# A graph layer in one program: one common order of VectorE, ScalarE and TensorE within a step, smaller chunks of nodes at the end, and a fourth buffer for gathered rows

### Which function is being tuned?

```python
msg  = relu(x[src] + edge_attr @ We.T + be)               # 206250 x 128
aggr = segment_sum(msg, dst, 6250)
h = (1 + eps) * x + aggr
h = relu(batch_norm(h @ W1.T + b1)) @ W2.T + b2
h = relu(layer_norm(h) * ln_g + ln_b + x)
x2 = layernorm(x + h)
y  = segment_sum((x2 @ W)[src], dst) + x2 @ W_self
out = layernorm(x2 + y)
```

### What does the change do?

`XB` goes from 3 to 4, so there is a fourth buffer for gathered rows. The chunks become nine of 4 tiles, five of 2 and three of 1. Two stages to a position hold from 16 groups before the end, not four, and a chunk starts no earlier than position 1 of such a step. The loops of ACT, DVE and PE are put into a new order. On DVE finished runs are now added first, then come the stages of position 0, the additions of the group's rows, and only then `sums` of the group before. On PE `total` moves from the head of the step to a place after `project(g + 1, 0)`, the stages move between the quads, and the blocks of a step are spread over four places, not three. The transposes of the next group wait for `halves`, not for `sums`; `total` in return waits until both transposes of the next group have been copied out. On ACT a quad is evacuated between the two copies of transposes, and the relus come later.

```diff
--- before.py
+++ after.py
@@ -22,7 +22,7 @@
 WW = 512
 EPS = 1e-5
 
-XB = 3
+XB = 4
 NX = 6
 WIN_AFTER = 3
 IDX = 8
@@ -65,7 +65,7 @@
         self.CG += self.CG % 2
         self.SL = -(-N // SLAB)
         full = self.TB - 1
-        sizes = [4] * 11 + [3, 1, 1]
+        sizes = [4] * 9 + [2] * 5 + [1] * 3
         assert sum(sizes) == self.TB
         self.chunks = []
         t = 0
@@ -95,7 +95,7 @@
         self.cg_step = [g for g in range(self.G) for _ in self.cgs[g]]
 
     def ticks(self, g):
-        return 2 if g >= self.G - 4 else 1
+        return 2 if g >= self.G - 16 else 1
 
     def nodes_at(self):
 
@@ -110,7 +110,7 @@
         slots = [(g, p) for g in range(self.G + 60) for p in range(POS) for _ in range(self.ticks(g))]
         nxt = 0
         for c in range(self.C):
-            while slots[nxt][0] < self.done[c] + 1:
+            while slots[nxt] < (self.done[c] + 1, int(self.ticks(self.done[c] + 1) > 1)):
                 nxt += 1
             steps = []
             for k in range(self.STAGES):
@@ -901,19 +901,19 @@
                 some(0)
                 if g + 1 < G:
                     attributes(g + 1, 0)
+                some(1)
                 for c, k in plan.due.get((g, 0), []):
                     stage(0, c, k)
-                some(1)
+                if g + 1 < G:
+                    attributes(g + 1, 1)
+                some(2)
                 if g < G:
                     relu(g, 0)
-                if g + 1 < G:
-                    attributes(g + 1, 1)
+                some(3)
+                for c, k in plan.due.get((g, 1), []):
+                    stage(0, c, k)
                 if g < G:
                     relu(g, 1)
-                some(2)
-                for c, k in plan.due.get((g, 1), []):
-                    stage(0, c, k)
-                some(3)
                 for c, k in plan.due.get((g, 2), []):
                     stage(0, c, k)
                 if g == 4:
@@ -1308,16 +1308,16 @@
             shift()
             marks = [0]
             for g in range(STEPS):
+                for r in adds_in.get(g, []):
+                    run_add(r)
+                for c, k in plan.due.get((g, 0), []):
+                    stage(0, c, k)
+                if g < G:
+                    adds(g)
                 if g >= 1 and g - 1 < G:
                     if (g - 1) % 8 == 0:
                         registers(g - 1)
                     sums(g - 1, bases_now[g - 1])
-                if g < G:
-                    adds(g)
-                for c, k in plan.due.get((g, 0), []):
-                    stage(0, c, k)
-                for r in adds_in.get(g, []):
-                    run_add(r)
                 if g + 1 < G:
                     one_hot(g + 1)
                 ahead = plan.cgs[g + 1] if g + 1 < G else []
@@ -1450,7 +1450,7 @@
                 if 2 * g + h:
                     pe.wait_ge(s_eaT, 2 * g + h)
                 if g >= 2 and h == 0:
-                    pe.wait_ge(s_acc, g - 1)
+                    pe.wait_ge(s_half, g - 1)
                 for j in range(JH):
                     ins = nc.tensor.transpose(psT[:, j * P:(j + 1) * P], ea_sb[b][:, h * JH + j, :], ident[:, :])
                 ins.then_inc(s_T, 1)
@@ -1480,6 +1480,7 @@
 
             def total(g):
                 pe.wait_ge(s_half, g + 1)
+                pe.wait_ge(s_eaT, min(2 * g + 6, 2 * G))
                 if g == 0:
                     pe.wait_ge(s_fold, 1)
                 nc.tensor.matmul(psA[:, 0:W], half_sums[g % 2][:, :], fold[:, :], start=True, stop=True).then_inc(s_tot, 1)
@@ -1603,38 +1604,40 @@
                 quads = [(cg, q) for cg in cgs for q in range(4)]
                 cut = len(quads) // 4
                 todo = plan.blocks.get(g, [])
-                third = -(-len(todo) // 3)
+                part_ = -(-len(todo) // 4)
 
                 def counts_(k):
                     for cg, q in quads[k * cut:(k + 1) * cut]:
                         count(cg, q)
 
                 def denses(k):
-                    for r, u, i in todo[k * third:(k + 1) * third]:
+                    for r, u, i in todo[k * part_:(k + 1) * part_]:
                         dense(r, u, i)
 
                 counts_(0)
-                if 1 <= g <= G:
-                    total(g - 1)
                 denses(0)
-                counts_(1)
                 if g + 1 < G:
                     transposes(g + 1, 0)
+                counts_(1)
                 for c, k in plan.due.get((g, 0), []):
                     stage(0, c, k)
-                counts_(2)
                 denses(1)
                 if g + 1 < G:
                     transposes(g + 1, 1)
+                counts_(2)
+                denses(2)
+                if g + 1 < G:
                     project(g + 1, 0)
+                if 1 <= g <= G:
+                    total(g - 1)
+                counts_(3)
                 for c, k in plan.due.get((g, 1), []):
                     stage(0, c, k)
-                counts_(3)
                 if g + 1 < G:
                     project(g + 1, 1)
                 for c, k in plan.due.get((g, 2), []):
                     stage(0, c, k)
-                denses(2)
+                denses(3)
                 if g < G:
                     segments(g)
                 if g == 4:
```

### Where does the old version spend its time?

One profiled execution on the slowest core, in us unless ns is written; L12 is line 12 of the kernel. 1 busy time (PEld: TensorE's weight loads), 2 busy tenths in 40 slices (PEclk: granted clock), 3 DMA queues, 4 the chain that ended last, 5 costly groups with the idle time before them and its releaser, 6 DMA issues.

```text
span 2183.3 us, 38671 instructions
## 1 busy us (share of the span) xinstructions
PE 1737.4 (80%) x14351; PEld 1341.1 (61%) x14351; DVE 1241.9 (57%) x1894; ACT 939.0 (43%) x2083; POOL 1558.1 (71%) x1642
## 2 busy tenths in 40 slices
PE   5577777788788878878868878899978878568877
PEld 4466666667666666766656656666656656456644
DVE  6576876766786686776676676342233232232355
ACT  2265555456555545545545545332222222232223
POOL 6777777777777777767667767777777777777730
PEclk9799999899989999989989999999999999879998
DMA  7545565456655565566646746677647656436656
GB/s 222 171 154 191 180 191 181 154 177 204 190 178 191 181 194 190 190 187 203 210 155 203 218 158 215 187 212 214 192 146 210 190 175 176 128 107 181 193 157 150
DMA packets 343697, 398.78 MB, mean 183 GB/s; under 512 B 113390, under 2 KB 277738, under 8 KB 342866
## 3 DMA queue, kind: packets, MB, share of 16 engines
q1 hardware_dynamic: 274834, 208.46, 32.0%
q0 software_dynamic: 52544, 108.57, 18.6%
q10 hardware_dynamic: 16128, 79.21, 9.4%
HBM read 306.54 MB, written 89.55 MB: 181 GB/s over the span
## 4 chain that ended last, share of the span: by engine, by line
POOL 21%; PE 14%; issue 9%; DVE 4%; ACT 2%; DMA 1%; DVEq 0%; POOLq 0%; ACTq 0%
POOL xg L719 21%; PE psD L1586 4%; PE psC L1521 3%; PE psM L1465 2%; PE psT L1477 2%; PE psT L1455 1%; PE psC L1586 1%; DVE xg L1182 1%; DVE lr L1202 1%; ACT cb_r L833 1%; ACT eaT L803 1%; DVE lr L1200 0%; DMA xg<-x_plus_be,src_all 0%; ACT xg L814 0%; PE psT L1485 0%
## 5 line engine op out<-in xcount | busy, mean ns | idle before, releaser
L719 POOL DMA_INDIRECT xg<-x_plus_be,src_all x1568 | 1490.7, 951 | 516.2 <-issue 469.9
L1465 PE MATMUL psM<-WeT,eaT 128*128 128x128 f32 x3232 | 470.6, 296 | 90.3 <-DVE xg L1182 84.7
L1521 PE MATMUL psC<-lr 128*128 128x196 f16 x3136 | 373.5, 257 | 163.0 <-ACT cb_r L833 130.1
L1465 PEld LDWEIGHTS psM<-WeT,eaT 128*128 128x128 f32 x3232 | 431.8, 209 | 105.9 <-issue 98.1
L803 ACT COPY eaT<-psT 128x512 f32<-128x512 f32 x404 | 235.7, 583 | 563.0 <-PE psT L1455 559.7
L1521 PEld LDWEIGHTS psC<-lr 128*128 128x128 f16 x3136 | 262.9, 101 | 251.8 <-issue 129.8
L1182 DVE TENSOR_TENSOR xg<-psM,xg 128x512 f32<-128x512 f32 x404 | 259.7, 685 | 272.0 <-DMA xg<-x_plus_be,src_all 271.1
L833 ACT CAST cb_r<-psC 128x392 f16<-128x392 f32 x784 | 349.0, 490 | 66.2 <-PE psC L1521 65.4
L1202 DVE TENSOR_TENSOR lr<-psI,keyd 128x3136 f16<-128x3136 f16 x196 | 349.2, 1782 | 0.0
L1169 DVE TENSOR_TENSOR acc<-acc,psT 128x64 f32 x202 | 44.4, 220 | 499.0 <-PE psT L1485 481.4
L1455 PE MATMUL psT<-ident,ea 128*128 128x128 f32 x1616 | 264.8, 289 | 78.5 <-DVE acc L1169 45.4
(11 more groups left out here) (166 smaller groups left out, 812.9 us busy)
## 6 DMA issues: line engine op xcount, KB each, us to landing
ea<-in_edge_attr SPq DMA_DIRECT2D x202, 512.0 KB
counts<-cb_r ACTq DMA_DIRECT2D x98, 784.0 KB
pn<-counts SPq DMA_DIRECT2D x132, 512.0 KB
xg<-x_plus_be,src_all POOLq DMA_INDIRECT x1568
pn<-counts SPq DMA_DIRECT2D x12, 384.0 KB
pn<-in_x SPq DMA_DIRECT2D x2, 1536.0 KB, 13.3
x_plus_be<-pn SPq DMA_DIRECT2D x2, 1536.0 KB
pn<-counts SPq DMA_DIRECT2D x12, 256.0 KB
```

The lines of the kernel that those rows point to most:

```text
L719: pool.indirect_dma_start(rows_[:, j, :], None, table, bass.IndirectOffsetOnAxis(ap=index[:, j:j + 1], axis=0)).then_inc(signal, 16)
L1465: ins = nc.tensor.matmul(psM[h][:, j * D:(j + 1) * D], eaT[h][:, j, :], WeT[:, :], start=True, stop=True)
L1521: ins = nc.tensor.matmul(psC[q % 2][:, i * KEYS:(i + 1) * KEYS], Lh[b][:, m, :], Rh[b][:, m, :], start=t == 0, stop=t == TW - 1)
```

### How long did it take before?

| | us |
|---|---|
| median of 3 runs | 2183.18 (2182.62 to 2192.62) |
| the profiled execution, its own time | 2184.99 |
| its span in the trace | 2183.3 |
| POOL busy | 1558.1 (71%) |
| PE busy | 1737.4 (80%) |
| DVE busy | 1241.9 (57%) |
| ACT busy | 939.0 (43%) |

### What happened to the run time?

Faster: a run takes 2.6% less time than it did.

The changed kernel took 2130.76 us (median of 4 runs, 2129.54 to 2131.10), the kernel before 2186.05 us beside it (2182.62 to 2192.62). The ratio is 0.9743, with a 95% interval of 0.9716 to 0.9769. The forecast was 2128 us. In this version the lines from L1480 on stand one further down: `total` is L1486, a quad's matmuls L1522, a dense matmul L1587. One dense block is three matmuls.

A forecast was written before the change was run, and what follows sets the result against it. POOL's gathers set a floor of 9.99 us a group, other engines bound the middle stretch, and an end path follows. Gains of 35 us (loop) and 20.7 (end) sum to 55.7, giving 2128 us, range 2117 to 2155.

The forecast's parts named there:

- the stretch: Middle of the loop, 47 groups: a group takes 10.84 us, 0.85 over POOL's pace, and should take 10.0.
- dense matmuls waiting for `pn<-counts`: PE's dense matmuls waiting for loaded pieces of counts: named as a sign that the prediction is wrong.
- alone it is worth one group, 9.99 us: Gather loop: a fourth buffer only lets POOL run one group further ahead; lower bound 10 us, upper 37.9.
- if half of these 77 us goes: PE's stops mid-loop, 32 us for finished runs and 45 for evacuations: halving them gives 10.0 us a group.
- The ring: Loop dependence of DVE's `sums` and `adds` with PE's `project` and `total`: 8.4 us a group, bounds 8.0 and 10.7.
- 5 us gained: Last gather to last `segments`: distance falls from 10.7 to 5.5 us, as the last steps hold fewer blocks.
- (a): Loop: only the fourth buffer counts, groups stay at 10.8 us; 2152 us, chance 0.16 with what lies between.
- (b): End: it shortens little, as the chain of 18 stages sets it at 22 us; 2139 us, chance 0.08.
- (c): Loads become the bound from step 158, some 11 us a step, 26 us lost; 2154 us, chance 0.04.
- (e): All of it and more: no wait of POOL left and a shorter last path; 2118 us or less, chance 0.07.
- (d): Loop: slower, the ring closes above POOL's pace; at 10.8 us it gives 2204 us; chance 0.07.
- (f): Stops return elsewhere in the same size and moved blocks push the last gather back; about 2180 us, chance 0.04.

The follow-up runs named there:

- the run with two moved lines: Kernel before with only run_add moved to the head of VectorE's step, ahead of sums and the messages' additions; ratio 0.9859 to the kernel before.
- after: The changed kernel with the whole change, against the kernel before: 2130.76 us, ratio 0.9743.
- the loads go first: Changed kernel with SyncE issuing a step's pieces ahead of a node chunk's x rows; ratio 0.9745 to the kernel before.
- LAST 1: Changed kernel with pieces loaded ahead of x rows, and only the last node chunk left for the final slabs, not two; ratio 0.9750 to the kernel before.
- the otherwise changed kernel: Changed kernel with run_add put behind the messages' additions, ahead of the first node stage; ratio 0.9828 to the kernel before.

### Why the prediction came out as it did

| term | predicted gain, us | measured in the two profiled runs |
|---|---|---|
| last gather (the loop) | 35 | 41.2 (2099.85 to 2058.70) |
| last gather to last segments | 5 | -0.3 (11.8 to 12.05) |
| segments to first block of the last tiles | 15.7 | 14.4 (30.6 to 16.2) |
| last slabs | 0 | -1.2 (41.0 to 42.2) |
| sum | 55.7 | 54.1 |

**What bounds the kernel** was read rightly. POOL's pace of 9.99 us is the floor, and with its waits for `segments` gone the loop ends where that pace puts it. One reading there was loose: the 40 us that POOL lost in the stretch were set against its waits with issue in them, 40.8 us; net they are 35.1. The loop's term was 6 us too small: I left 3 us of waits and none was left, and the first 48 gathers took 49.1 instead of 52.0 us in this execution. That is no effect of the change: in the other kernels they took 48.2 to 52.3 us, small chunks or not.

**The sum** came nearer than its terms. The loop gave 6.2 us more than forecast and the end 7.8 less, so the 1.6 us between 55.7 and 54.1 are luck. After the last gather 70.5 us follow, not 63. And the prediction had named dense matmuls waiting for `pn<-counts` as a sign that it is wrong: one such wait came, and it lies in the term that failed.

**Fourth place.** The forecast that "alone it is worth one group, 9.99 us" was right in size (12.9) and in that the groups keep their pace. That the place is needed beside the orders was not.

**New orders.** The stretch came to 10.10 us a group against the 10.0 forecast, but the step "if half of these 77 us goes" was wrong in what it counted. It was the 32 us of stops for finished runs that held the groups. The 45 us of stops for evacuations were all but slack: they stand unchanged in the run with two moved lines, at 10.19 us a group, and in after they only change their releaser (38.6 us for one-hots). The clock made up for the missing part: 21.3 us of stops taken away also took 11.5 us off PE's busy time. The earlier trace rows pointed at this, and the working gave it no number.

**The ring.** It closes below POOL's pace, as forecast: POOL waits nowhere, so the upper bound of 10.7 us is excluded (its terms, 8.4, 1.2 and 1.0, add up to 10.6). The 8.4 us themselves show in no row. VectorE's waits for `total` grew by 37.6 us and cost nothing.

**The end.** The failed step is "5 us gained" from the last gather to the last `segments`. The distance of 5.5 us was right for what PE has to do, 5.6 us once the loads go first. But the small chunks put the x rows of the last chunk at the head of SyncE's queue in a step whose pieces PE needed at once. In the kernel before such a load stood as long, up to 13.0 us:

```profile
SPq L610 <- DVE pn L1271: 21.6, 2, 13.0
```

Neither there nor in after with the old chunks did a dense matmul wait for a piece near the end. The working had costed the pieces by their bytes and rows and had not asked what they are queued behind. The 15 us of the next step were 16.2: 3.6 us to the end of `sums`, 11.5 for the stages from L1242 to L1294, 1.0 to the first block. Instead of 21 dense matmuls after the last gather there are 30: the three blocks of the last group's own step come behind it too.

**Smaller pieces** cost next to nothing in bandwidth. The DMA share between 1600 and 1800 us is 0.65 as before:

```profile
1600.00:1800.00 200.00, 176.53 (x1275) 124.27 (x1273) 64.87 (x148) 58.30 (x119) 151.22 (x161) 0.96 0.65 188
```

Queue 1 moved the same bytes in 38,352 more packets, for 16 x (0.336 x 2129.2 - 0.320 x 2183.3) = 268 us of engine time, 7 ns a packet, 17 us on each of 16 engines over the span. The shares are rounded, so the 268 us are good to some 30. The Trainium skill (DMA: Bandwidth & Descriptors, Specifications) gives 512 bytes as the least for line rate. The 2154 us that the prediction set beside it did not come: the queue's share rose from 32.0 to 33.6% only.

**Last slabs.** They got 1.2 us longer. The first six matmuls take 2.65 us where they took 1.47. Before, blocks stood in front of them and kept PE at work; now PE waits there for the last chunk's stages. The granted clock was 0.52 from 2086.95 to 2089.50 us, so nearly all at the lower level, where it was 1.00 from 2142.26 to 2143.60 us before. That explains the size. With LAST 1, where blocks stand in front again, the clock is 1.00 just ahead of the slabs and three matmuls take 0.81 us; but that kernel differs in more.

**Rivals.** (a) fell with the stretch at 10.10 us; it had the fourth place as the part that counts in the loop, and it is run_add. (b) fell: the chain took 11.5 us. (c) showed as one wait of 6.0 us for a piece, from the queue's order and not from the share. Of (e) one half came, no wait of POOL is left, but the last path is not shorter. (d) and (f) fell.

### What carries over to other kernels?

Of several stops of a busy engine only some cost time, and their lengths don't tell which: here 32.0 us of them cost 31 us and 45.0 us next to nothing, and why the latter were slack no run shows. Remove one kind at a time to learn it. Work that frees a bank for another engine did better here ahead of work on gathered rows. A new place in a step must be followed down SyncE's queue as well: a load that waits for a computation holds up every load behind it.

### What did the runs show of the hardware?

- **A stop costs more than its length.** The same 3542 or 3543 matmuls kept PE busy for 417.2 us at a granted clock of 0.94, and for 405.6 or 405.7 us at 0.97, when 15 to 21 us of stops for finished runs had gone. With the stops back in the otherwise changed kernel they took 415.3 us at 0.94. At 0.94 more of the stretch lay at the lower of the clock's two levels, 1.2 and 2.4 GHz. The Trainium skill (TensorE: Matmul & The Clock Gate, What's actually happening) says that "the default state is throttled, and activity releases the throttle", which agrees.
- **The gather's pace is its own.** The 1568 gathers of `x_plus_be` took POOL 0.949 to 0.954 us each on average in all 14 kernels, with an issue of 0.30 us between. In the kernel before, 160 gathers took 151.6 us between 600 and 800 us, with VectorE busy for 75% of the time, and 159 took 151.5 us between 1600 and 1800 us, with VectorE at 32%.
